# Respacing the start, the shared-weight load and the weight splits of an attention plus mixture-of-experts kernel

### Which function is being tuned?

```python
x = x + layernorm(attn(layernorm(x)))       # x: 8 x 256 x 256
x = x + layernorm(ffn(layernorm(x)))
# attn: q, k, v = x@Wq, x@Wk, x@Wv; rotary on q, k; causal softmax(q k / sqrt(8)) v; @Wo + b_out
# ffn, over 2048 tokens:
scores = sigmoid(xt @ w_router.T)
topk_w, topk_i = top_k(scores, 2); topk_w /= sum(topk_w)
out = sum over the 2 chosen e of topk_w * (silu(xt @ wg[e].T) * (xt @ wu[e].T)) @ wd[e].T
out += sum over j in 0, 1 of (silu(xt @ sg[j].T) * (xt @ su[j].T)) @ sd[j].T
```

### Which lines change?

Seven things are done. GpSimd's zeroing of VZ, ones3 and B3 goes to VectorE, ahead of its other work, under a semaphore `bare`. TensorE gets products that nobody reads (`idle`, 128x128 float32 into an unused part of PSUM): 12 before the first product, 36 after the fourth projection and 3 after each of the first seven `late` stages. ScalarE does one small copy at the very start. The load of CF moves from the start to the batch of constants, and the second batch's inputs wait for the projection weights. The first shared weight block, which was issued as three transfers in one go after the transposes of tile 5, is issued in three parts, one behind each of the transfers of maxima 8, 9 and 10. `early` waits for the first tile's transposes alone, `late` for the second's. The order of some copies changes: `weighed` goes to the end of a step, some front stages move by one to three places, the splits of weight blocks 2, 3 and of the last are set at fixed chunks, and the `combine` at the end of the first dense part comes ahead of the splits of its place and takes its second bank first.

```diff
+SHARED = 8
+WARM = (12, 36, 3)
-ORDER = "x a 2 b d l s0 s1 m0 s2 w v V t m1 W m2 m3 s3 T"
+ORDER = "x a 2 b d l s0 s1 m0 s2 w v V t m1 m2 m3 s3 T W"
...
             if q == 1:
                 w = DENSE - 2 if m < 2 else DENSE - 1
+            elif q == 2:
+                w = DENSE + m
+            elif q == 3:
+                w = DENSE + IC + m // 2
+            elif q == NK + 1:
+                w = LAST - IC + m
...
+        if c == DENSE + 1:
+            out.append(("combine", DENSE - 1))
         out.extend(("split", q, m) for q, m in pieces.get(c, ()))
...
             def early(k):
-                turned(k)
+                turned_in(e, 2 * (k // 8))
...
             def late(k):
+                turned_in(e, 2 * (k // 8) + 1)
...
+            def idle(n):
+                for _ in range(n):
+                    mm(bank(7, 256, 384), mean[:, :], mean[:, :], True)
...
                 if what == "mean":
                     e.wait_ge(zero, 1)
+                    idle(WARM[0])
                     e.wait_ge(d_wq, 16)
...
+                    if i == 3:
+                        idle(WARM[1])
...
                     late(i)
+                    if i < LEAD:
+                        idle(WARM[2])
...
-            eng.dma_start(CF[:, :], cf32).then_inc(d_cf, 16)
...
+            e.wait_ge(zero, 1)
+            copy(YC[:, 0, 0:1], mean[:, 0:1])
...
         @block.vector
+            eng.memset(VZ[:, :, :, :, :], 0.0).then_inc(bare, 1)
+            eng.memset(ones3[:, :], 0.0).then_inc(bare, 1)
+            eng.memset(B3[:, :], 0.0).then_inc(bare, 1)
+            e.wait_ge(bare, 1)
+            eng.memset(VZ[:, :, :, :, :].rearrange("p b k a (m x) -> p (b k a m) x", x=48)[:, :, 8:9], 1.0).then_inc(bare, 1)
+            e.wait_ge(bare, 2)
+            eng.memset(ones3[0:3, :], 1.0).then_inc(bare, 1)
...
             def combine(c):
-                for q in range(4):
+                for q in (2, 3, 0, 1) if c == DENSE - 1 else range(4):
...
         @block.gpsimd
-            eng.memset(VZ[:, :, :, :, :], 0.0).then_inc(zero, 1)
...
-            eng.memset(ones3[:, :], 0.0).then_inc(zero, 1)
-            eng.memset(B3[:, :], 0.0).then_inc(zero, 1)
...
         @block.sync
+            e.wait_ge(d_wq, 16)
             load_xt(1)
             load_x(1)
             def constants():
+                eng.dma_start(CF[:, :], cf32).then_inc(d_cf, 16)
...
-                    elif i == 5:
-                        shared(0, 0)
                 elif what == "turned":
...
+                    if SHARED <= i < SHARED + 3:
+                        shared(0, 0, i - SHARED)
```

More of the change, by code:

```diff
@@ L46 @@
 FRONT = {"f_stats": -94, "f_dev": -93, "f_qkv": -78, "f_taken": -79, "f_rope": -74, "f_first": -69, "f_second": -67, "f_third":
-         -63, "q": -59, "k": -57, "k_first": -68, "k_third": -64, "f_fourth": -62, "k_twice": -61}
+         -63, "q": -59, "k": -57, "k_first": -68, "k_third": -61, "f_fourth": -62, "k_twice": -61}
 FRONT0 = {"f_stats": -102, "f_dev": -93, "f_qkv": -79, "f_taken": -79, "f_rope": -80, "f_first": -73, "f_second": -72,
-          "f_third": -67, "q": -67, "k": -64, "k_first": -72, "k_third": -71, "f_fourth": -67, "k_twice": -63}
-FRONT1 = {"f_stats": -98, "f_dev": -96, "f_qkv": -78, "f_taken": -79, "f_rope": -79, "f_first": -79, "f_second": -73, "f_third":
-          -69, "q": -61, "k": -60, "k_first": -78, "k_third": -72, "f_fourth": -68, "k_twice": -67}
+          "f_third": -69, "q": -69, "k": -66, "k_first": -72, "k_third": -71, "f_fourth": -69, "k_twice": -65}
+FRONT1 = {"f_stats": -98, "f_dev": -96, "f_qkv": -77, "f_taken": -78, "f_rope": -78, "f_first": -78, "f_second": -71, "f_third":
+          -68, "q": -60, "k": -59, "k_first": -77, "k_third": -71, "f_fourth": -67, "k_twice": -66}
 BACK = {"b_turn": 46, "b_turned": 45, "b_out": 53, "b_taken": 54, "b_dev": 55, "b_add": 57, "b_stats2": 61, "b_dev2": 63,
         "b_norm2": 65, "b_turn2": 70, "b_high": 69, "b_low": 68, "b_route": 73, "b_kept": 73}
-ORDER = "x a 2 b d l s0 s1 m0 s2 w v V t m1 W m2 m3 s3 T"
+ORDER = "x a 2 b d l s0 s1 m0 s2 w v V t m1 m2 m3 s3 T W"
 PICKS = ((0, 14), (14, 2))
@@ L440, in build @@
         dn4, l_acc = sem("dn4"), sem("l_acc")
-        zero = sem("zero")
+        zero, bare = sem("zero"), sem("bare")
         wo_s, wo_c, d_b3 = sem("wo_s"), sem("wo_c"), sem("d_b3")
@@ L555, in tops @@
                 return t
-            def turned(n):
-                for T in range(2):
-                    turned_in(e, 2 * (n // 8) + T)
             def corners(o):
@@ L618, in weigh @@
                 e.wait_ge(v_1, 2 * b + 2)
+                e.wait_ge(bare, 4)
                 if m == 0:
@@ L781, in _ @@
                     e.wait_ge(d_b3, 48)
-                    e.wait_ge(zero, 9)
+                    e.wait_ge(bare, 5)
                     c = take(s)
@@ L838, in _ @@
                     e.wait_ge(r_r, i + 1)
-                    e.wait_ge(zero, 5)
+                    e.wait_ge(zero, 4)
                     e.wait_ge(d_k[T], 16 * (i // 2))
@@ L1299, in _ @@
                 elif what == "down":
-                    if dense(i) and ends(i) and i < NC - 1:
+                    if dense(i) and ends(i) and i not in (DENSE - 1, NC - 1):
                         combine(i)
+                elif what == "combine":
+                    combine(i)
                 elif what == "o_stats":
@@ L1343, in _ @@
             t.then_inc(zero, 1)
-            eng.memset(VZ[:, :, :, :, :], 0.0).then_inc(zero, 1)
-            e.wait_ge(zero, 5)
-            eng.memset(VZ[:, :, :, :, :].rearrange("p b k a (m x) -> p (b k a m) x", x=48)[:, :, 8:9], 1.0).then_inc(zero, 1)
-            e.wait_ge(zero, 6)
-            eng.memset(ones3[:, :], 0.0).then_inc(zero, 1)
-            eng.memset(B3[:, :], 0.0).then_inc(zero, 1)
-            e.wait_ge(zero, 8)
-            eng.memset(ones3[0:3, :], 1.0).then_inc(zero, 1)
-            e.wait_ge(zero, 9)
             def deviation(i, ve, rs, k):
@@ L1488, in constants, with shared @@
                 eng.dma_start(CR[:, :].bitcast(mybir.dt.uint16), crf).then_inc(d_cr, 16)
[L1490 to L1494, removed]
+            def shared(j, q, k):
+                lo, hi = PIECES[k]
+                if q:
+                    e.wait_ge(w_lo, IC * (NK - 1) + hi)
+                eng.dma_start(RAW[raw_of(q)][:, 768 * lo:768 * hi], wsh[j, :, 768 * lo:768 * hi]).then_inc(d_sh[k], 16)
             for s in stages:
@@ L1522, in _ @@
                                       NMT[24 * a:24 * a + 24, i % 2, :]).then_inc(d_nm[a], 16)
+                    if SHARED <= i < SHARED + 3:
+                        shared(0, 0, i - SHARED)
                 elif what == "prepare" and i == 4:
                     e.wait_ge(wo_c, 7)
-                    e.wait_ge(zero, 8)
+                    e.wait_ge(bare, 3)
                     for r in range(3):
@@ L1537, in _ @@
                 elif what == "split" and i == NK - 1 and s[2] == 4:
-                    shared(1, NK + 1)
+                    for k in range(3):
+                        shared(1, NK + 1, k)
                 elif what == "finish":
```

### What does the profiler show before the change?

How to read it: one execution, slowest core, us unless ns; L and a number is a source line. 1 busy time by engine, 2 the same in 40 slices (tenths; PEclk the granted TensorE clock), 3 DMA queues, 4 the chain that set the end, 5 groups by cost and what they waited for, 6 DMA issues and landing times.

```text
span 687.3 us, 14918 instructions
## 1 busy us (share of the span) xinstructions
PE 627.5 (91%) x5740; PEld 496.5 (72%) x5740; DVE 544.3 (79%) x1078; ACT 396.9 (58%) x749; POOL 331.1 (48%) x525
## 2 busy tenths in 40 slices
PE   5288699999999988999998999999999998999994
PEld 2033345555555646888888999999999998888883
DVE  2889889999998872476968888888888888358994
ACT  1324467677777786444245777777877787422230
POOL 4214457667756674100246444544454530078854
PEclk9558899999999999999999999999999999999998
DMA  3943627435533000000338676777776763022311
GB/s 103 179 95 49 195 51 130 89 58 96 99 62 56 20 12 16 16 9 1 99 102 313 230 259 232 263 237 257 230 278 220 261 229 126 24 84 79 100 60 48
DMA packets 79670, 87.09 MB, mean 127 GB/s; under 512 B 54352, under 2 KB 69072, under 8 KB 79600
## 3 DMA queue, kind: packets, MB, share of 16 engines
q0 software_dynamic: 11872, 54.53, 23.7%
q1 hardware_dynamic: 67312, 30.95, 19.4%
q10 hardware_dynamic: 416, 0.66, 0.3%
HBM read 63.83 MB, written 9.31 MB: 106 GB/s over the span
## 4 chain that ended last, share of the span: by engine, by line
PE 64%; DVE 16%; POOL 6%; issue 5%; DMA 3%; ACT 3%; SPq 1%; POOLq 0%; DVEq 0%; ACTq 0%
PE PS L527 61%; DVE NM L993 4%; POOL YG L1407 3%; DVE NM L989 3%; DMA QT<-NMT 2%; PE PS L538 1%; PE PS L735 1%; DVE QC L960 1%; POOL RS L1357 1%; DVE RR L956 1%; ACT PF L858 1%; DMA CB<-in_cbf 1%; ACT WH L822 1%; DVE QC L972 1%; DVE RA L949 1%
## 5 line engine op out<-in xcount | busy, mean ns | idle before, releaser
L1198 DVE TENSOR_TENSOR HF<-SS,PS 128x256 f32<-128x256 f32 (+2 forms) x141 | 68.6, 487 | 71.8 <-ACT SS L904 42.6
L1277 DVE TENSOR_TENSOR WL<-RAW,WH 128x768 fp32r<-128x768 f32 x125 | 118.1, 958 | 8.2 <-ACT WH L822 8.2
L858 ACT ACTIVATE PF<-PS 128x1536 f32<-128x1536 f32 x64 | 92.7, 1448 | 38.4 <-PE PS L527 37.6
L1414 POOL TENSOR_SCALAR_AFFINE_SELECT PF<-PF 128x512 f32<-128x512 f32 x128 | 83.2, 673 | 64.3 <-ACT PF L858 63.8
L904 ACT ACTIVATE SS<-PS 128x256 f32<-128x256 f32 (+2 forms) x141 | 61.9, 439 | 86.5 <-PE PS L527 85.8
L527 PE MATMUL PS<-WH,HH 128*128 128x256 f32 x355 | 103.2, 291 | 5.0 <-issue 2.5
L822 ACT ACTIVATE WH<-RAW 128x768 fp32r<-128x768 f32 x125 | 103.0, 842 | 0.0
L822 ACT ACTIVATE HH<-HF 128x256 fp32r<-128x256 f32 (+1 forms) x120 | 58.1, 484 | 77.4 <-DVE HF L1198 74.3
L527 PE MATMUL PS<-WL,HH 128*128 128x256 f32 x355 | 100.3, 282 | 0.0
L527 PE MATMUL PS<-WH,HL 128*128 128x256 f32 x355 | 100.3, 282 | 0.0
L527 PE MATMUL PS<-XGH,WH 128*128 128x256 f32 x320 | 90.4, 282 | 0.8
(11 more groups left out here) (199 smaller groups left out, 1396.8 us busy)
## 6 DMA issues: line engine op xcount, KB each, us to landing
ys<-YO SPq DMA_DIRECT2D x16, 256.0 KB, 2.8
RAW<-in_wsh SPq DMA_DIRECT2D x4, 768.0 KB, 7.3
XT<-in_xt SPq DMA_DIRECT2D x8, 256.0 KB, 4.0
X<-in_x SPq DMA_DIRECT2D x8, 256.0 KB, 3.9
xn<-YY SPq DMA_DIRECT2D x16, 128.0 KB, 1.7
out<-X SPq DMA_DIRECT2D x16, 128.0 KB, 1.7
ys<-YO SPq DMA_DIRECT2D x7, 128.0 KB, 2.3
RAW<-in_wsh SPq DMA_DIRECT2D x2, 384.0 KB, 8.1
```

Of the source, the lines that this page charges most:

```text
L858: eng.activation(PF[:, i % 3, :], PS[:, 0:1536], ACT.Exp, scale=SCALE).then_inc(expd, 1)
L1198: eng.tensor_tensor(hf, ss, both(c, bank(b))[1], ALU.mult).then_inc(free[b], 1)
L1277: eng.tensor_tensor(WL[q % 2][:, c], RAW[raw_of(q)][:, c], WH[q % 2][:, c].bitcast(F32), ALU.subtract).then_inc(w_lo, 1)
L1414: eng.affine_select(out=o, in_=o, pattern=[[0, 4], [1, 128]], base=0, channel_multiplier=-1, compare_op=ALU.is_ge, fill=0.0).then_inc(zero ...
```

### What were the times without the change?

| what | value |
|---|---|
| profiled execution, its own time | 689.01 us |
| span in the trace | 687.3 us |
| TensorE busy | 627.5 us (91%) |
| VectorE busy | 544.3 us (79%) |
| ScalarE busy | 396.9 us (58%) |
| GpSimd busy | 331.1 us (48%) |
| TensorE granted clock, first 6 of 40 slices (17.2 us each) | 0.9, 0.5, 0.5, 0.8, 0.8, 0.9 |
| chain that ended last: TensorE, VectorE, GpSimd, issue, DMA | 64%, 16%, 6%, 5%, 3% |

### What did the forecast say?

The prediction took TensorE to bound the feed-forward part, and VectorE, TensorE and transfers in turn the attention part; 3 + 1 + 3 + 3.5 + 4 = 14.5 us off 690.4 gave 676 us, range 669 to 683.

### Did it help?

The kernel now needs 1.5% less time.

The kernel takes 679.84 us, the median of ten runs (677.72 to 683.69), against 689.09 us before, also of ten runs (687.60 to 693.77). The ratio is 0.9848, with a 95% interval of 0.9818 to 0.9879. The profiled execution took 680.90 us, with a span of 679.2 us.

A forecast was written before the change was run, and what follows sets the result against it.

The forecast's parts named there:

- 7.5 us for a transfer of maxima and two waits: 3.5 us back from the maxima transfer queued behind shared weights, plus 4 us from waits at both dense parts.
- 7 us for the start and the clock: 3 us for zeroing and table load, 1 us for the mean product, 3 us for full clock from 40 to 60 us.
- The transfer of maxima behind the shared weights: Maxima transfer queued behind three shared-weight transfers costs TensorE 5.1 us; with the weights behind it, about 3.5 us comes back.
- The two waits around the routed part: Waits for ACC ending the first dense part (1.8 us) and ahead of the second (2.5 us) nearly vanish: 4 us.
- The start: GpSimd's zeroing (2.67 us) and ScalarE's table load (1.28 us) move off the chain: 3 us; faster mean product: 1 more.
- The clock from 40 to 60 us: Clock 0.64 there; TensorE's 17 us busy would be about 11 at full clock; VectorE nearly as tight, so 3 of 6 us.
- The feared way to a slower kernel: 36 slow idle products hold first scores from 28.5 to 34 us, weights delay transposes: about 694 us; slower by over 1%: 0.02.

### Why was the prediction right in the direction and 4 us too low?

**What made the kernel faster.** Two moves carry most of the 9 to 10 us (689.09 to 679.84 us by the medians, ratio 0.9848). The first shared weight block no longer stands in the DMA queue ahead of a transfer of row maxima: with its three transfers put back there, the kernel took 683.89 us, TensorE waited 6.2 us for the maxima (5.1 us in the kernel before), and the next transfer of maxima was issued at 91.97 us instead of 87.02. And the last weight block is split one piece to each routed chunk: with the five splits back in one piece it took 683.08 us. TensorE then waited 2.5 us ahead of the second dense part, at the end for a low part that VectorE made only behind its five subtractions of 4.43 us; ScalarE's copy, held up by five copies of 3.78 us, was ready 1.9 us before that. These two alone, on the kernel before, gave 683.27 us against 689.93, with nothing done at the front.

**The sum.** The forecast added 14.5 us up; 9.25 us were measured. Its 7.5 us for a transfer of maxima and two waits held up: putting the two moves back one at a time cost 4.05 and 3.2 us, and both alone on the kernel before gave 6.7 us. Its 7 us for the start and the clock did not: about 3 us are left for all that is not the two moves.

**The transfer of maxima behind the shared weights, forecast at 3.5 us: right.** Putting the load back cost 4.05 us. The forecast named the queue alone; the profile adds that the clock falls in the wait (0.56 from 80 to 90 us, against 0.83 with the whole change), and the products behind it took 6.14 us in the chain, against 3.75.

**The two waits around the routed part (2.5 us ahead of the second dense part, 1.8 us for ACC), forecast at 4 us together: right in sum, mostly by one of them.** The one ahead of the second dense part alone is worth 3.2 us by the times. The one for ACC shrank only from 1.8 to 1.0 us and now ends on VectorE's low part of a weight block; between the traces 1.1 us was gained there. From the last maxima transfer to the first store of the output the traces differ by 5.0 us (379.3 before, 374.3 with the whole change).

**The start, forecast at 3 us for the zeroing and the table load out of the way and 1 more for a faster mean product: right where it was read, wrong as a term of the sum.** The first projection was scaled 4.1 us sooner, but the first transfer of maxima only 0.25 us sooner. The step that failed is to carry this head start to the end as if the next stage cost nothing. In that stage the idle products behind each `late` stage (1.65 us for three, at half the clock) moved the chain from VectorE to TensorE. Without them that transfer was issued at 40.62 us instead of 43.84, and the kernel took 676.61 us (ratio 0.9796, interval 0.9759 to 0.9832, which just overlaps that of the whole change); its profiled execution, the slowest of five, had lost that lead by 72 us.

**The clock from 40 to 60 us, forecast at 3 us: wrong.** The granted clock did rise, from 0.64 to 0.99 between 40 and 60 us, and the time did not follow: with no idle product at all the kernel took 679.84 us, just as with all of them. This equal time hides two parts: the 12 and the 36 without the three behind `late` were 3.2 us faster than none (676.61 us), at a clock of only 0.66 from 40 to 60 us. What the first 12 gave (the mean product took 1.46 us instead of 2.90, and the first projection was scaled 2.0 us sooner than without them) was spent behind `late`, and VectorE is busy for 17.93 of the 20 us in which the clock is full. The Trainium skill, "TensorE: Matmul & The Clock Gate", section "What's actually happening", has the clock set by how busy the engine was lately, with half rate as the idle state. The trace agrees: 0.51 from 20 to 40 us before the change, which has the 11.5 us wait for KT. The feared way to a slower kernel, the 36 idle products at the slow pace until about 34 us, did not come: behind the first 12 they took 8.20 us and ended at 22.3 us.

**Open.** About 3 us of the whole are neither of the two moves (683.27 against 679.84 us, measured at different times), and the two profiled executions are only 0.5 us apart at the first store of the output. The zeroing and the respaced splits behind the first dense part are candidates; neither was run alone. That three idle products cost 3 us is bare in the first transfers of the traces; on the whole time it rests on medians with intervals that overlap, and six did not cost more than three (678.95 us).

### What carries over to other kernels?

A bulk load in the same queue ahead of a small transfer that an engine waits for can cost twice, in the wait and in the clock that falls with it (here 6.2 us of wait, products that took 6.14 us instead of 3.75 behind it, and 4.05 us of the whole time); put it behind the small one, in parts. Copies and subtractions that prepare work some chunks ahead belong one to a chunk, not in one piece ahead of what is needed now; and where a wait is for two engines, look which of them ends last. A head start is worth what is left of it at the next point where all engines meet, so read it there; and products that only keep a clock up have to be checked against the chain at the low clock, at which the first of them may run.

### What did the runs show of the hardware?

Two executions with the same instructions up to the last routed chunks, the whole change and that with the last splits by the old rule, differ by 3.0 us at the last transfer of maxima (246.85 and 243.88 us). The first was even 0.7 us ahead at the first transfer. Of the 3.7 us between these, 0.9 us were lost from the third to the fourth transfer and 1.2 us from the twelfth to the thirteenth. The windows (busy times, then the granted clock) are from these two places. The whole change:

```profile
80.00:84.00 4.00, 4.00 (x30) 1.67 (x26) 3.36 (x8) 1.30 (x3) 1.28 (x5) 0.65 0.00 0
206.00:212.00 6.00, 4.86 (x45) 2.81 (x45) 3.23 (x8) 3.68 (x9) 3.17 (x9) 0.72 0.75 154
```

With the last splits by the old rule:

```profile
80.00:84.00 4.00, 4.00 (x50) 2.09 (x46) 3.93 (x11) 1.68 (x4) 1.89 (x6) 1.00 0.00 0
206.00:212.00 6.00, 6.00 (x91) 3.82 (x89) 4.63 (x8) 4.34 (x10) 3.43 (x7) 1.00 0.72 138
```

The clock falls in one execution and not in the other, where TensorE works in short pieces between VectorE's maxima. This fits the spread of the ten runs of the whole change, 677.72 us at a mean clock of 0.980 and 683.69 at 0.964; a difference of 1 to 2 us in one trace is not yet a cause.

At the start the clock column is no guide. It reads 1.00 for the first 8 us in the kernel before, in the whole change and with no idle product at all, but the same mean product took 2.90 us in the first and the last and 1.46 us behind the 12 idle products. There the durations tell the pace.
